# Layer 1 of a Perceiver kernel: keys and queries split over 128 rows into staging, then placed in the head stacks by DMA

### Which function is being tuned?

```python
# layer 1: NH = 16 heads, DH = 32, H = 512; x is the context, latents the output of layer 0
h = jnp.concatenate([x, latents], axis=1)
q = (latents @ q_w + q_b).reshape(b, k_len, NH, DH)
kv = (h @ kv_w + kv_b).reshape(b, p + k_len, NH, DH, 2)
kmat, v = (kv[..., 0], kv[..., 1])
attn = jnp.einsum('bkhd,bnhd->bhkn', q, kmat) / DH
attn = jnp.where(full_mask[:, None, None, :], attn, -jnp.inf)
attn = jax.nn.softmax(attn.astype(jnp.float32), axis=-1)
attn_out = jnp.einsum('bhkn,bnhd->bkhd', attn, v).reshape(b, k_len, H)
attn_out = attn_out @ out_w + out_b + residual
out = rmsnorm(attn_out, postnorm_w)
out = jax.nn.gelu(out @ mlp_w1 + mlp_b1) @ mlp_w2 + mlp_b2
return out + residual
```

### Which lines change?

For all units but the first of each half, the split of a queries or keys job is one ScalarE and one VectorE instruction over all 128 rows of the bank, with a bias in column form, into staging: `q_st` for queries, the second slots of `gel` (high) and `tmp` (low) for keys. The sync engine then issues four DMAs for each part, one for each head's 32 rows, to the stacks (16 for a pair of `q` and `k`), and the three DMAs that GpSimd issued before. The weight loads that fall into layer 1 stand in the same program of the sync engine, at fixed places of the plan. Queries and keys jobs and output products (`o`) come one head earlier in the plan.

```diff
@@ -86,12 +86,12 @@
             if u or h:
                 plan.append(("c", u, h - 1) if h else ("c", u - 1, G1 - 1))
             if u:
-                plan += {0: [("v", u, 0), ("v", u, 1)], 1: [("x", u - 1, 1)], 4: [("o", u - 1, 0)],
-                         5: [("o", u - 1, 1)]}.get(h, [])
+                plan += {0: [("v", u, 0), ("v", u, 1)], 1: [("x", u - 1, 1)], 3: [("o", u - 1, 0)],
+                         4: [("o", u - 1, 1)]}.get(h, [])
             if h == 6:
                 plan.append(("x", u, 0))
-            if u < UNITS - 1 and h in (2, 3, 6, 7):
-                plan.append(("qk"[h in (3, 7)], u + 1, h // 4))
+            if u < UNITS - 1 and h in (1, 2, 5, 6):
+                plan.append(("qk"[h in (2, 6)], u + 1, h // 4))
     u = UNITS - 1
     ln = each("L", 0)
     return plan + ln[:2] + [("c", u, G1 - 1)] + [("x", u, 1)] + ln[2:] + [("o", u, 0), ("o", u, 1)]
...
@@ -99,7 +99,9 @@
 
 L1_PLAN = l1_plan()
 L1_JOBS = [e for e in L1_PLAN if e[0] not in "sx"]
-L1_QK = [e for e in L1_PLAN if e[0] in "qk"]
+L1_PARTS = [e for e in L1_PLAN if e[0] in "qk" and e[1] == 0]
+PUT = 4 * 16
+NPA = 2 * G1 + 4
 
 
 class Seg:
...
@@ -300,6 +303,8 @@
 
         def f32(a):
             return a.bitcast(F32)
+
+        q_put, k_put = [q_st[:, c, :] for c in range(2)], [gel[:, 1, :].bitcast(F32R), tmp[:, 1, :].bitcast(F32R)]
 
         ring = [stack.enter_context(nc.psum_tensor(f"ring{i}", [P, 512], F32)) for i in range(4)]
         S = [stack.enter_context(nc.psum_tensor(f"scores{i}", [P, 2, 512], F32)) for i in range(2)]
...
@@ -385,6 +394,74 @@
 
             def load_ctx(h, p, dst):
                 sp.dma_start(dst, ctx[h, p * TP:(p + 1) * TP].rearrange("t p n -> p t n")).then_inc(ctx_ld[p], 16)
+
+            def load_sets(h, first, last):
+                with sp.Fori(first, last) as n:
+                    load_set(n + h * W_HALF, n)
+
+            def l1(s):
+                def load_next(g, k):
+                    load(g, s.n + k, SET_L1 + k)
+
+                sp.wait_ge(mask_done, s.h + 1)
+                alone(sp)
+                sp.dma_start(f32(mask_row), mask_raw).then_inc(mask_st, 16)
+                for kind, u, i in L1_PLAN:
+                    if kind == "q" and u:
+                        sp.wait_ge(hi_done, s.job((kind, u, i)) + 1)
+                        alone(sp)
+                        for f in range(4):
+                            sp.dma_start(f32(lq[i][QH, f, :]), f32(q_put[0][f * DH1:(f + 1) * DH1, :])).then_inc(qh_put, 16)
+                        sp.wait_ge(ring_free, s.job((kind, u, i)) + 5)
+                        alone(sp)
+                        for f in range(4):
+                            sp.dma_start(f32(lq[i][QL, f, :]), f32(q_put[1][f * DH1:(f + 1) * DH1, :])).then_inc(ql_put, 16)
+                    if kind == "k":
+                        b = u % HB
+                        sp.wait_ge(hi_done, s.job((kind, u, i)) + 1)
+                        sp.wait_ge(mask_st, 16 * (s.h + 1))
+                        alone(sp)
+                        if u:
+                            for f in range(4):
+                                sp.dma_start(f32(lk[i][KH, f, :]), f32(k_put[0][f * DH1:(f + 1) * DH1, :])).then_inc(kh_put, 16)
+                            sp.wait_ge(ring_free, s.job((kind, u, i)) + 5)
+                            alone(sp)
+                            for f in range(4):
+                                sp.dma_start(f32(lk[i][KL, f, :]), f32(k_put[1][f * DH1:(f + 1) * DH1, :])).then_inc(kl_put, 16)
+                            sp.wait_ge(qh_put, PUT * (puts(s, u, i) + 1))
+                            alone(sp)
+                        sp.dma_start(f32(lq[i][QH2, :, :]), f32(lq[i][QH, :, :])).then_inc(stack_done, 16)
+                        sp.dma_start(f32(lk[i][MASK_AT:MASK_AT + 1, :, 0:SEQ]),
+                                     f32(mask_row[:, b * SEQ:(b + 1) * SEQ]).unsqueeze(1).broadcast_to([1, 4, SEQ])
+                                     ).then_inc(stack_done, 16)
+                        if u:
+                            sp.wait_ge(kh_put, PUT * (puts(s, u, i) + 1))
+                            alone(sp)
+                        sp.dma_start(f32(lk[i][KH2, :, :]), f32(lk[i][KH, :, :])).then_inc(stack_done, 16)
+                    if kind == "c":
+                        k = 2 + u // HB
+                        if (u, i) == (0, 3):
+                            load_next(WO, 1)
+                        if u % HB == 3 and i == 0:
+                            load_next(WQ, k)
+                            load_pa(s.n + k, SET_L1 + k)
+                        if u % HB == 3 and i == 2:
+                            load_next(WK, k)
+                        if u % HB == 3 and i == 5:
+                            load_next(WV, k)
+                        if (u, i) == (HB, 7):
+                            load_next(WO, 2)
+
+            def load_half(h, last):
+                n, k = h * W_HALF + SET_L1 + 1, SET_L1 + 1
+                load_sets(h, 1, k)
+                load(WQ, n, k)
+                load(WK, n, k)
+                load_pa(n, k)
+                load(WV, n, k)
+                l1(only("l1", h))
+                load(WO, n + 2, k + 2)
+                load_sets(h, k + 3, last)
 
             pro = only("pro", 0)
             load_ctx(0, 0, xn)
...
@@ -615,15 +686,6 @@
                         pool.wait_ge(row_done, NT * (s.h + 1))
                         alone(pool)
                         phase_load(4)
-                    if kind == "k":
-                        pool.wait_ge(hi_done, s.job((kind, u, i)) + 1)
-                        alone(pool)
-                        b = u % HB
-                        pool.dma_start(f32(lq[i][QH2, :, :]), f32(lq[i][QH, :, :])).then_inc(stack_done, 16)
-                        pool.dma_start(f32(lk[i][KH2, :, :]), f32(lk[i][KH, :, :])).then_inc(stack_done, 16)
-                        pool.dma_start(f32(lk[i][MASK_AT:MASK_AT + 1, :, 0:SEQ]),
-                                       f32(mask_row[:, b * SEQ:(b + 1) * SEQ]).unsqueeze(1).broadcast_to([1, 4, SEQ])
-                                       ).then_inc(stack_done, 16)
                     if kind == "v":
                         vh = lv[:, 2 * i:2 * i + 2, 0:G1 * 64].rearrange("p t (e n) -> p t e n", n=64)
                         tmp_lo(s.job((kind, u, i)), vh[:, :, :, 0:32], vh[:, :, :, 32:64],
...
@@ -870,7 +932,19 @@
                         act.wait_ge(ring_free, s.job(("c", u, 4 * i + 3)) + 5)
                         a_.activation(lc[0][:, i, :], csum[:, i, :], ACT.Copy).then_inc(ch_done, 1)
                         continue
-                    if kind in "qk":
+                    if kind == "q" and u:
+                        if puts(s, u, i):
+                            act.wait_ge(qh_put, PUT * puts(s, u, i))
+                        act.wait_ge(ring_full, s.job(e) + 1)
+                        a_.activation(q_put[0], ring[s.bank(e)][:, 0:SEQ], ACT.Identity,
+                                      bias=pa[:, 2 * G1 + i:2 * G1 + i + 1]).then_inc(hi_done, 1 + s.outputs_after(e))
+                    if kind == "k" and u:
+                        if puts(s, u, i):
+                            act.wait_ge(kh_put, PUT * puts(s, u, i))
+                        act.wait_ge(ring_full, s.job(e) + 1)
+                        a_.activation(k_put[0], ring[s.bank(e)][:, :], ACT.Identity,
+                                      bias=pa[:, 2 * G1 + 2 + i:2 * G1 + 3 + i]).then_inc(hi_done, 1 + s.outputs_after(e))
+                    if kind in "qk" and not u:
                         bank = ring[s.bank(e)]
                         act.wait_ge(ring_full, s.job(e) + 1)
                         dst, hi, width = (lq[i], QH, SEQ) if kind == "q" else (lk[i], KH, KEYS1)
...
@@ -1253,8 +1327,17 @@
                     if kind in "sx":
                         continue
                     bank = ring[s.bank(e)]
-                    if kind in "qk":
-                        parts = 3 * (s.h * len(L1_QK) + L1_QK.index(e))
+                    if kind == "q" and u:
+                        if puts(s, u, i):
+                            dve.wait_ge(ql_put, PUT * puts(s, u, i))
+                        lo_of(s, None, e, q_put[0], q_put[1], pa[:, 2 * G1 + i:2 * G1 + i + 1], bank[:, 0:SEQ])
+                    if kind == "k" and u:
+                        if puts(s, u, i):
+                            dve.wait_ge(kl_put, PUT * puts(s, u, i))
+                        dve.wait_ge(tmp_done, s.stage(("v", u - 1, 1)) + 3)
+                        lo_of(s, None, e, k_put[0], k_put[1], pa[:, 2 * G1 + 2 + i:2 * G1 + 3 + i])
+                    if kind in "qk" and not u:
+                        parts = 3 * (s.h * len(L1_PARTS) + L1_PARTS.index(e))
                         dst, lo, hi, width = (lq[i], QL, QH, SEQ) if kind == "q" else (lk[i], KL, KH, KEYS1)
                         for f in range(4):
```

(34 more changed lines are left out.)

### What did one profiled run look like?

How to read it: one execution, slowest core, us unless ns; L and a number is a source line. 1 busy time by engine, 2 the same in 40 slices (tenths; PEclk the granted TensorE clock), 3 DMA queues, 4 the chain that set the end, 5 groups by cost and what they waited for, 6 DMA issues and landing times.

```text
span 3494.7 us, 55546 instructions
## 1 busy us (share of the span) xinstructions
PE 3303.2 (95%) x19648; PEld 2882.8 (82%) x19648; DVE 2065.7 (59%) x3568; ACT 1705.9 (49%) x3681; POOL 1389.3 (40%) x1495
## 2 busy tenths in 40 slices
PE   7999999999999988889999999999999999888899
PEld 6888888888878877777878888888888787777777
DVE  5555566555563388884265555665555624888832
ACT  3444444444443388773344444444444434787632
POOL 5333344333342255453153434444343423554521
PEclk9999999999999999999999999999999999999999
DMA  3111111111111211112221101111110122111111
GB/s 108 50 33 48 33 48 31 43 39 34 47 34 58 78 30 41 25 34 85 78 77 33 49 27 45 36 37 48 33 48 28 40 63 70 28 41 25 45 59 39
DMA packets 66910, 161.70 MB, mean 46 GB/s; under 512 B 22417, under 2 KB 22545, under 8 KB 65745
## 3 DMA queue, kind: packets, MB, share of 16 engines
q1 hardware_dynamic: 59136, 135.77, 12.7%
q0 software_dynamic: 7632, 24.06, 2.8%
HBM read 138.68 MB, written 8.39 MB: 42 GB/s over the span
## 4 chain that ended last, share of the span: by engine, by line
PE 78%; DVE 12%; ACT 5%; POOL 2%; issue 2%; DMA 0%; ACTq 0%; SPq 0%; DVEq 0%; POOLq 0%
PE ring L1338 68%; PE ring L1358 5%; PE scores L1338 4%; DVE arena L1262 4%; ACT probs L705 2%; DVE nms L973 2%; DVE nm L971 2%; PE ring L1606 1%; ACT arena L879 1%; POOL hT_lo L474 1%; DVE arena L938 1%; POOL probs L490 1%; DVE res L967 1%; DVE tmp L962 1%; DVE tmp L951 0%
## 5 line engine op out<-in xcount | busy, mean ns | idle before, releaser
L1338 PE MATMUL ring<-w_hi,arena 128*128 128x512 f32 x2176 | 737.9, 398 | 33.0 <-DVE arena L1262 19.8
L457 POOL TENSOR_TENSOR w_lo<-w_raw,w_hi 128x1024 fp32r<-128x1024 f32 (+1 forms) x224 | 507.2, 2269 | 356.0 <-ACT w_hi L683 355.7
L474 POOL TENSOR_TENSOR arena<-tmp,arena 128x512 fp32r<-128x512 f32 x160 | 209.8, 1311 | 898.5 <-ACT arena L700 898.5
L490 POOL TENSOR_SCALAR probs<-probs,rc 128x256 f32<-128x256 f32 (+1 forms) x768 | 412.3, 552 | 364.2 <-DVE rc L977 363.7
L705 ACT ACTIVATE probs<-scores,nms 128x257 f32<-128x257 f32 (+1 forms) x768 | 411.5, 541 | 255.5 <-DVE nms L973 250.1
L1338 PEld LDWEIGHTS ring<-w_hi,arena 128*128 128x128 f32 x2176 | 412.3, 189 | 124.1 <-issue 28.1
L1338 PE MATMUL ring<-hT_hi,w_hi 128*128 128x512 f32 (+1 forms) x1280 | 473.8, 370 | 7.0 <-POOL hT_lo L474 3.4
L1338 PE MATMUL ring<-hT_hi,w_lo 128*128 128x512 f32 (+1 forms) x1280 | 471.9, 369 | 0.0
L1338 PE MATMUL ring<-hT_lo,w_hi 128*128 128x512 f32 (+1 forms) x1280 | 471.7, 369 | 0.0
L1338 PE MATMUL ring<-w_lo,arena 128*128 128x512 f32 x1088 | 430.1, 395 | 0.0
L967 DVE TENSOR_TENSOR res<-ring,res 128x512 f32<-128x512 f32 x416 | 285.2, 686 | 226.4 <-PE ring L1338 219.0
(11 more groups left out here) (97 smaller groups left out, 6407.5 us busy)
## 6 DMA issues: line engine op xcount, KB each, us to landing
w_raw<-wsets SPq DMA_DIRECT2D x208, 512.0 KB, 3.6
vr_raw<-vrows SPq DMA_DIRECT2D x52, 256.0 KB, 3.8
arena<-arena POOLq DMA_DIRECT2D x32, 256.0 KB, 3.1
res<-x SPq DMA_DIRECT2D x16, 256.0 KB, 3.6
latents<-res POOLq DMA_DIRECT2D x4, 1024.0 KB, 4.8
arena<-arena POOLq DMA_DIRECT2D x32, 128.0 KB, 2.2
res<-latents POOLq DMA_DIRECT2D x4, 1024.0 KB, 6.1
out<-res SPq DMA_DIRECT2D x16, 256.0 KB, 2.0
```

The costliest lines, as they stand in the source:

```text
L457: ins = g.tensor_tensor(W[1][:, lo:lo + width], w_raw[:, lo:lo + width], f32(W[0][:, lo:lo + width]), ALU.subtract)
L474: g.tensor_tensor(dst_lo, src, f32(dst_hi), ALU.subtract).then_inc(tmp_done, 1)
L490: ins = g.tensor_scalar(dst[:, q, :], dst[:, q, :], rc[:, j, q:q + 1], 1.0, ALU.mult, ALU.mult)
L1338: ins = t_.matmul(dst, lhs[a], rhs[b], start=(k == 0), stop=(k == n - 1))
```

### How long did it take before?

| what | us |
|---|---|
| time, median of 3 runs (3494.0 to 3500.22) | 3497.09 |
| the profiled execution: its time; its span | 3496.54; 3494.7 |
| TensorE (PE) busy in the span | 3303.2 |
| VectorE (DVE) busy | 2065.7 |
| ScalarE (ACT) busy | 1705.9 |
| GpSimd (POOL) busy | 1389.3 |
| from 1190 to 1590 us of the span (400 us, layer 1 of the first half): PE busy | 334.82 |
| the same stretch: DVE; ACT; POOL | 331.42; 294.83; 194.28 |

### What did the forecast say?

The prediction took TensorE as busiest but not full (334.8 us of a 400 us stretch), with its waits for splits on the path. It summed 3497 - 40 - 10 = 3447 us and predicted 3448 us, range 3422 to 3478 us.

### Did it help?

The kernel now needs 0.97% less time.

The changed kernel took 3461.97 us (median of 4 runs, 3459.36 to 3466.05) against 3495.68 us for the kernel before in the same comparison: a ratio of 0.9903, 95% interval 0.9885 to 0.9920, 33.7 us less. The profiled execution has a span of 3458.1 us, 36.6 us under that of before.

What follows compares the result with a forecast made beforehand.

Steps and rivals of the forecast that it cites:

- Bank waits: Layer 1's attention: TensorE waits 51.3 us for piecewise splits; 56/64 is 45 us, 5 left, so 40 us gained.
- an instruction over 128 rows costs hardly more than one over 32: Splits on ScalarE and VectorE: 689 and 750 ns at 512 columns, against 566 and 614 ns for each small piece.
- The missed step: TensorE's other waits (transposed probabilities, softmax): relieved engines, and GpSimd without DMA issues, should shorten them by roughly 10 us more.
- the move of queries and keys by one head: Plan of layer 1: queries and keys one head earlier leave about three heads, some 13 to 15 us, for the chain.
- the chain of placing and copying: From split to scores: placing 2 to 3 us, copy inside the stack 3.1 us to landing, within about three heads.
- way to slower: Stacks: 19 DMAs outlast three heads, first scores wait about 3 us, 28 times, near 3531 us; chance of slower 0.09.
- the 10 us: TensorE's other waits in layer 1: roughly 10 us less through relieved engines and GpSimd without its DMA issues.

### Why was the prediction right, and where a step of it missed?

The forecast was 3448 us within 3422 to 3478; 3461.97 us was measured, 33.7 us faster than before instead of about 50.

**Main cause.** The gain comes from making each split of a queries or keys bank in one 128-row instruction on each engine instead of four 32-row ones. Shown: with the new order of jobs (the plan), staging and placing DMAs all kept and only the four pieces put back, the kernel took 2.3% longer than the kernel before (3574.79 against 3496.59 us), where the change as a whole takes 1.0% less. Against the changed kernel TensorE's listed waits were then 78.8 us longer and its busy time 33.4 us, at a mean clock of 0.981 instead of 0.989. Against the kernel before, the 51.3 us for which TensorE had waited for these splits are gone with the change. One piece costs ScalarE 0.69 us for keys where four took 2.80 us, and VectorE 0.75 us where four took 3.03 us. The Trainium skill, "ScalarE: Activation LUTs", section "Rules for kernel authors", gives about 0.3 us per ACTIVATE and about 0.83 ns per element; taken for the 512 elements of a row, one costs 0.73 us and four 2.9 us by that estimate, and the trace agrees (0.69 and 2.80 us).

**Bank waits: the mechanism was right, the size 11 us too small.** The forecast took 40 us from the 51.3 us for which TensorE waited for the piecewise low parts. That wait vanished whole. The forecast had scaled it to the 56 of 64 splits that change, but none of its 54 waits stood behind the other eight (the first is at 1238.71 us, after all splits of the half's first unit), and it left 5 us that didn't stay. With the one-piece split on the old order of jobs the wait was gone as well. That an instruction over 128 rows costs hardly more than one over 32 was read from medians that mix 256 and 512 columns (566 and 614 ns); at 512 columns the two cost the same, a quarter of 2.80 us being 0.70 us against 0.69, and the forecast's sum doesn't change by it.

**The missed step.** The forecast let the relieved engines shorten TensorE's other waits by roughly 10 us. Those waits grew by about 20 us instead, a miss of 30 us on this term. The 11 us of the bank waits and 5 us of TensorE's own busy time made up for about half of it: 51 + 5 - 20 = 36 us, against 36.6 us between the spans. Exponentials and context sums did give back 12 us (9.2 to 5.1 and 9.0 to 0.8 us), but the wait for normalised probabilities grew by 25 us (25.7 to 50.5), and 6 us came from a keys product that the new plan put ahead of the low parts of its weights.

**What the forecast left at nothing: the clock.** TensorE's 5 us would have been about 13 without the lower clock. Of twelve units two had a granted clock under 1.00 before (0.96) and six after (0.93 to 0.96). At 1.00 TensorE is busy for 37.2 us of a unit before and 36.4 to 36.6 after; over the twelve it should have been 9 us less and was 1.3 us less (449.9 and 448.6 us), so the lower clock took back some 8 us (an estimate from these windows).

**What the forecast didn't price: the plan.** It counted the move of queries and keys by one head only as time for the DMAs. On its own, in the kernel before, the new plan took 3567.39 against 3502.93 us, 64 us slower; moving only a unit's second pair of queries and keys jobs gave the same ratio, 1.0189. In the old plan a unit's second keys product was followed by the next unit's value products, 5.85 us of TensorE's work during which ScalarE, VectorE and GpSimd caught up with the softmax. The new plan puts a head without such work there. About half of the loss is waiting and half the lower clock: of 67.3 us between the spans 33.3 are listed waits of TensorE, and it was busy 34.2 us longer with the same matmuls at a mean clock of 0.978 instead of 0.991. With the one-piece split only 1.78 us of that wait remains in each unit; with four pieces it is 2.08 and 1.84 us, and the granted clock then falls (0.64 in the next 4 us of the unit looked at).

**Why the plan pays all the same.** With the one-piece split and the old plan the kernel took 3479.12 us against 3502.93 before (ratio 0.9937), and TensorE waited 36.5 us for copies inside the stacks, if the waits without a named releaser are read as the same. The forecast gave the chain of placing and copying three heads, some 13 to 15 us; in the changed kernel it is 11.7 us from the start of a first keys split (1279.18 us) to the score that needs it (1290.83). It counted landings of 2 to 3 us and named issuing only in its way to slower, without a time: 19 issues of about 0.6 us took 12.4 us in a row on the sync engine. In the changed kernel the last copy was issued from 1286.62 us; TensorE never waited for it, but if it lands 3.1 us after the start of its issue, as GpSimd's did before, only about 1.1 us was left (an estimate). So the way to slower that the forecast named was real in its mechanism: on the old plan there were 14 such waits of 2.1 to 3.8 us, where it had 28 of about 3, and the kernel was still faster than before. Landing itself took 1.8 us for 32 KB and 2.0 us for 64 KB. The Trainium skill, "DMA: Bandwidth & Descriptors", section "Anatomy of one DMA — SWDGE (gpsimd) path", has a nearly constant 2.0 us for setup and completion, there for GpSimd's DMAs; the 1.8 and 2.0 us of these, from the sync engine, are near it.

**GpSimd.** Its relief was counted inside the 10 us. Moving its DMA issues to the sync engine, on the new plan and with the pieces, gave 3558.35 against 3567.39 us, 9 us.

**Open.** Why the clock falls in some units of the changed kernel and not in others of the same work isn't shown. Doing the low parts of the keys' weights earlier ended their wait but changed the time by less than its spread (3460.65 us against 3461.97), as the wait for normalised probabilities grew by 4.1 us. The one-piece split without staging wasn't tried, as its four heads have to be moved to other rows by something.

### What carries over to other kernels?

On ScalarE and VectorE an instruction's cost followed the columns of a row and not the number of rows (0.69 us for 128 x 512 on ScalarE, 2.80 us for four of 32 x 512), so split a bank over all 128 rows and let DMAs do the placing, if their issue time (here 0.6 us each, 12.4 us for 19) fits between producer and consumer. Price a change of order by itself: ask which long TensorE job had covered whose chain, and whether work that is tied to the old order, such as a weight preparation, has to move with it. After a wait on the busiest engine is removed, don't count its neighbours as shorter; look for the next chain that stands behind the same products.

### What did the runs show that I had not expected?

- A change of order that takes away half of the bank waits (25.5 to 12.9 us in a half) cost 1.9%, and the same order is part of a kernel that is 1.0% faster. The two parts of the change can't be valued apart: the plan costs 64 us with pieces and gains about 12 us with the one-piece split (ratios 0.9937 and 0.9903, whose intervals, 0.9913 to 0.9961 and 0.9885 to 0.9920, just overlap; the times, from two comparisons, differ by 17 us).
- Short idle times of TensorE cost more than themselves: after a stretch of 4 us with 1.59 us busy, the next 4 us had a granted clock of 0.64, with TensorE busy throughout. The mean clock of the execution fell from 0.991 to 0.978 when the plan alone was changed. The Trainium skill, "TensorE: Matmul & The Clock Gate", section "What's actually happening", tells that the clock has two states, 1.2 and 2.4 GHz, set by how busy the engine has been recently; the windows agree.
- Identical programs differ by their clock: ten runs of the one-piece split on the old plan lie between 3467.29 us at a mean clock of 0.991 and 3492.45 us at 0.981.
